# Small loads on two queues with x first, and expert weights loaded in twelve pieces between context tiles

**Profile.** How to read it: one execution, slowest core, us unless ns; L and a number is a source line. 1 busy time by engine, 2 the same in 40 slices (tenths; PEclk the granted TensorE clock), 3 DMA queues, 4 the chain that set the end, 5 groups by cost and what they waited for, 6 DMA issues and landing times.

```text
span 2137.9 us, 51836 instructions
## 1 busy us (share of the span) xinstructions
PE 1779.4 (83%) x15020; PEld 1325.0 (62%) x15020; DVE 1605.6 (75%) x4841; ACT 861.8 (40%) x2285; POOL 1015.3 (47%) x1504
## 2 busy tenths in 40 slices
PE   4969999920278866999999999999999999999997
PEld 3858888810167764666666666666666666666663
DVE  2777888858921116788888888888888888888874
ACT  2867888800033323333333333333333333333321
POOL 3323333310043335365665665665665665665554
PEclk9979999955589985999999999999999999999999
DMA  4000000010054631011011010110111011010000
GB/s 155 17 15 20 25 23 21 26 35 0 23 61 79 85 52 36 15 23 20 17 22 20 17 22 20 17 22 20 17 22 20 17 22 20 17 22 18 8 5 6
DMA packets 91182, 58.75 MB, mean 27 GB/s; under 512 B 16768, under 2 KB 82688, under 8 KB 91136
## 3 DMA queue, kind: packets, MB, share of 16 engines
q1 hardware_dynamic: 84480, 44.57, 7.2%
q0 software_dynamic: 6656, 13.64, 6.6%
HBM read 44.28 MB, written 13.89 MB: 27 GB/s over the span
## 4 chain that ended last, share of the span: by engine, by line
PE 54%; DVE 23%; issue 9%; DVEq 6%; DMA 3%; ACT 2%; POOL 1%; SPq 1%; POOLq 0%; ACTq 0%
PE psP L1584 13%; PE psO L1428 11%; PE psR L1420 7%; PE psS L1412 4%; DVE xsT L1083 4%; PE psR L1685 4%; PE psS L1547 3%; DVE arena L1093 2%; DMA rows_in<-h_rows,token 2%; ACT pT L1240 2%; DVE arena L925 2%; PE psR L1557 2%; PE psO L1557 1%; PE psP L1480 1%; PE psS L1606 1%
## 5 line engine op out<-in xcount | busy, mean ns | idle before, releaser
L1584 PE MATMUL psP<-w,xsT 128*128 128x384 f16 x3072 | 544.2, 327 | 1.8 <-issue 1.8
L1584 PEld LDWEIGHTS psP<-w,xsT 128*128 128x128 f16 x3072 | 295.3, 98 | 174.9 <-issue 6.1
L1240 ACT COPY pT<-psR 128x512 f32<-128x512 f32 x256 | 151.8, 593 | 460.1 <-PE psR L1420 460.1
L708 POOL TENSOR_TENSOR arena<-arena 128x512 f32<-128x512 f32 x192 | 249.6, 1300 | 91.9 <-DVE arena L1093 69.8
L1428 PE MATMUL psO<-vx,pT 128*64 128x18 f32 x4096 | 241.9, 215 | 1.5 <-ACT pT L1240 1.4
L1428 PEld LDWEIGHTS psO<-vx,pT 128*64 128x64 f32 x4096 | 229.1, 141 | 5.3 <-issue 1.5
L1685 PE MATMUL psR<-wo,aoT 128*128 128x512 f32 x256 | 142.4, 638 | 72.4 <-DVE arena L1093 39.0
L678 POOL TENSOR_TENSOR root<-veps,powr 128x3 f32<-128x3 f32 x70 | 62.0, 886 | 278.1 <-DVE veps L1174 277.9
L655 POOL DMA_INDIRECT rows_in<-h_rows,token x80 | 75.7, 946 | 246.8 <-DVE token L1042 144.6
L1420 PE MATMUL psR<-ident,es 128*128 128x128 f32 x1024 | 171.0, 292 | 19.4 <-ACT pT L1240 13.7
L772 DVE TENSOR_REDUCE mx<-psS 128x16 f32<-128x1024 f32 x128 | 156.5, 1223 | 19.3 <-PE psS L1412 12.7
(11 more groups left out here) (296 smaller groups left out, 3576.3 us busy)
## 6 DMA issues: line engine op xcount, KB each, us to landing
ctok<-in_ctx_dram SPq DMA_DIRECT2D x128, 64.0 KB, 1.8
vdup<-in_ctx_dram SPq DMA_DIRECT2D x128, 64.0 KB, 2.3
expert_rows<-rows_out SPq DMA_DIRECT2D x40, 128.0 KB, 2.0
h_rows<-hres SPq DMA_DIRECT2D x32, 128.0 KB, 1.8
arena<-in_L_ffn_W_dram SPq DMA_DIRECT2D x16, 256.0 KB, 4.2
out_dram<-result SPq DMA_DIRECT2D x64, 64.0 KB, 1.7
fetched<-expert_rows,fetch_row POOLq DMA_INDIRECT x128, 3.6
rows_in<-h_rows,token POOLq DMA_INDIRECT x80, 4.5
```

Source lines behind the costliest of these rows:

```text
L708: pool.tensor_tensor(z[:, 0:4, :], z[:, 0:4, :], z[:, 4 * c:4 * c + 4, :], ALU.add).then_inc(z_half, 1)
L1240: act.copy(pT[:, b].rearrange("p g k -> p (g k)"), psR[:, :]).then_inc(pT_sb, 1)
L1584: w = pe.matmul(psP[:, 0:3 * DM], xsT[:, buffer, x_part, e, :], w16[:, w_part, e, :], start=(e == 0 and part == 0), stop=(e == E1 - 1 and ...
```

**Timings so far.**

- median of 3 runs: 2127.72 us (2124.17 to 2130.78)
- profiled execution: 2139.8 us, span 2137.9 us
- PE busy: 1779.4 us (83%)
- DVE busy: 1605.6 us (75%)
- POOL busy: 1015.3 us (47%)
- ACT busy: 861.8 us (40%)
- HBM traffic: 44.28 MB read, 13.89 MB written

**Task.**

```python
x = x + jnp.tanh(g_xattn[0]) * _L0_xattn_ref(_layernorm(x, axis=-1), ctx_1024, ctx_1024, L0_xattn_Wq, ...)
x = x + jnp.tanh(g_ffn[0]) * _L0_ffn_ref(_layernorm(x, axis=-1), L0_ffn_Wr, L0_ffn_br, L0_ffn_W1, ...)
x = x + jnp.tanh(g_xattn[1]) * _L1_xattn_ref(_layernorm(x, axis=-1), ctx_1024, ctx_1024)
x = x + jnp.tanh(g_ffn[1]) * _L1_ffn_ref(_layernorm(x, axis=-1), L1_ffn_sim_matrix, L1_ffn_gates,
                                         L1_ffn_q_proj, L1_ffn_k_proj, L1_ffn_v_proj, L1_ffn_o_proj)
```

**Patch.** The first four tiles of x are issued ahead of the small loads. SyncE issues every second small load, and ScalarE the other eight, at the head of its program. The q, k and v weights are no longer loaded whole behind x: each is cut into four pieces of four experts (256 KB), and two of the twelve pieces follow each of the context tiles 2 to 7. VectorE waits for the twelve pieces where it waited for three loads.

```diff
             for s in LOOPED:
                 sp.sem_inc(s, C)
-            for dst, src in LOADS:
+            sp.dma_start(xres[:, 0:4, :], x_d[:, 0:4, :]).then_inc(x_in, 16)
+            for dst, src in LOADS[0::2]:
                 sp.dma_start(dst, src).then_inc(loads, 16)
-            sp.dma_start(xres[:, 0:4, :], x_d[:, 0:4, :]).then_inc(x_in, 16)
...
             sp.wait_ge(x_in, 16)
             sp.dma_start(xres[:, 4:T, :], x_d[:, 4:T, :]).then_inc(x_in, 16)
-            for e3, w in enumerate((q_proj, k_proj, v_proj)):
-                sp.dma_start(wqkv[:, :, e3, :], w.rearrange("e c h -> c e h")).then_inc(w32_in, 16)
+
...
             LATE = 4
-            for k in range(LATE):
-                for j in range(2):
-                    load_ctx(None, 2 * k + 2 + j)
+            PIECES = [(wqkv[:, e:e + 4, t, :], w.rearrange("e c h -> c e h")[:, e:e + 4])
+                      for e in range(0, E1, 4) for t, w in enumerate((q_proj, k_proj, v_proj))]
+            for i in range(2 * LATE):
+                load_ctx(None, i + 2)
+                for dst, src in PIECES[2 * i:2 * i + 2]:
+                    sp.dma_start(dst, src).then_inc(w32_in, 16)
...
-                dve.wait_ge(w32_in, 48)
+                dve.wait_ge(w32_in, 192)
...
         def _(act):
+            for dst, src in LOADS[1::2]:
+                act.dma_start(dst, src).then_inc(loads, 16)
             act.wait_ge(loads, 16 * len(LOADS))
```

**After the run.** Change in run time: -0.3%.

The kernel after takes 2123.40 us (median of 12 runs, 2117.43 to 2127.80) against 2129.78 us before (12 runs, 2124.17 to 2134.17), measured side by side. The ratio is 0.997, interval 0.9957 to 0.9983. That is 6.4 us less, between 3.6 and 9.2 us.

What follows compares the result with a forecast made beforehand. After the start and the third context tile's arrival, a fixed round of TensorE work per tile was taken to bound the first stage, so early gains last: 2127.7 - 2.9 - 2.6 = 2122.2 us, range 2117 to 2126.5.

Steps and rivals of the forecast that it cites:

- The start: VectorE's begin: gated by GpSimd's constants once the small loads come sooner, near 15.95 us, 2.9 us earlier.
- The wait for the third context tile: TensorE's 2.45 us stand behind three weight loads goes when the tile follows x's large load; 2.6 us in the sum.
- The slow side: Pieces hold context tiles back: 2.45 us lost on each of six tiles, time about 2137 us; slower given 0.04.
- The noise: Whole time: three earlier runs spread over 6.6 us, so faster by over 0.3% (0.38) and same (0.58) are both near.

Runs made afterwards that it cites:

- the first experiments: Against before: start alone 2123.80 us, pieces alone 2127.13 us, start alone plus output weights ahead of the third context tile 2130.80 us, before unchanged 2132.64 us.

**Why the prediction was right, and the step that was wrong.**

**Main cause.** The kernel became 6.4 us faster (2129.78 to 2123.40 us, 3.6 to 9.2 by the interval) because the early loads reach VectorE and TensorE sooner. VectorE starts 3.0 us earlier, at 15.87 us, and TensorE's 2.45 us wait for the third context tile is gone, so that this tile is transposed at 35.80 us in place of 41.46: 5.7 us. The new start gives all of this by itself: with x issued first and the small loads on two queues, but the weights whole, the kernel took 2123.8 us. The stages behind keep nearly all of the gain. In two executions whose clock ran alike the kernel after is 5.3 us ahead at the next value products (39.28 against 44.56 us), 5.0 at the first load of the experts' weights, behind the first pass and the routing (530.4 against 535.4) and 4.7 at the end of the span (2122.1 against 2126.8).

**Size and range.** Forecast were 2122 us and a gain of 5.5 us, just short of 0.3%. Measured were 2123.4 us and 6.4 us, with 5.7 us seen directly at the third tile. The interval of 3.6 to 9.2 us cannot tell these apart, so the forecast is borne out by places in the trace and not by the total.

**The start, right.** The forecast was that GpSimd's constants, not the loads, would gate VectorE, near 15.95 us and 2.9 us earlier. The trace names GpSimd as the releaser at 15.87 us. ScalarE, which waits for the small loads alone, went on at 15.42 us, so faster constants on GpSimd alone would have brought only some 0.4 us more here.

The Trainium skill, page "DMA: Bandwidth & Descriptors", section "Issuing engines are not separate DMA queues", says that transfers started from several engines share the same DMA engines, and that a second issuer only saves the sequencer's time. On the saving the runs agree: with two queues alone, eight issues left SyncE's queue and the first tiles of x went out 15.03 - 11.45 = 3.6 us earlier. They also landed in 3.9 us in place of 4.5, so that the large load of x, which waits for them there, went out 19.59 - 15.43 = 4.2 us earlier.

**The wait for the third context tile, right in size and wrong in cause.** The forecast credited 2.6 us to the new order, the tile ahead of the weights and the weights in pieces. With the start changed alone and the three weight loads whole and still ahead of the tile, the kernel took 2123.8 us, as good as the whole change (2123.4), and the tile was transposed at 35.81 us without a wait. The step that failed is that it took the weights' place in the queue as the only lever. The sum already had the large load of x going out near 13 us instead of 19.59, but did not carry this forward to what follows it: what stands behind it comes earlier too (the third context tile was issued at 29.83 us in place of 35.76, 5.9 us earlier), while the tile is needed only 3.0 us earlier. The 2.9 us between them cover a 2.45 us wait. The pieces alone, with the old start, took the wait away as well (transposed at 38.86 us, kernel 2127.1 us). Either half removes the same wait once, so their gains do not add. That the forecast's sum came out near all the same is luck in this step: it counted one of two remedies, and two pay as much as one. The wait was also worth a little less than the 2.6 us put in: with the pieces alone the value products behind the tile begin 2.2 us earlier (42.34 against 44.57).

**The large load's head start has two sources.** It waits for the first tiles of x to land, and for its turn in the queue. With x issued first but all small loads in one queue the turn came last and it went out at 16.63 us; with two queues and x behind them it waited for x and went out at 15.43; with both, at 13.38. The wait for the context tile was 0.52, 1.32 and 0 us, against 2.45. The first is short although the load went out last, because with all small loads in one queue VectorE starts at 18.67 us and the tile is wanted some 3 us later. With a fourth 1 MB array put ahead of the tile the wait was back at 3.10 us and the kernel at 2130.8 us, level with before in the median and 2.35 us ahead of it at the third tile.

**The slow side, named and absent.** The fear was that pieces would hold context tiles back. They land 3 us after issue and two of them take the queue about 1 us of a tile's round; no transpose of a context tile waited for its load in the first 90 us; the last piece was issued at 54.95.

**The noise, put too small.** The forecast took the 6.6 us spread of three runs as its measure. Over 35 runs beside the first experiments the unchanged kernel ranged from 2120.93 to 2136.32 us, 15.4 us. The 15.8 us between the first profiles of before and after are mostly this: a second profile of the unchanged kernel was 11.1 us shorter than the first, 5.9 of it before the experts' weights are loaded and 5.0 in the experts.

**What to carry to other kernels.**

When a change moves a large load forward, shift everything queued behind it before pricing any other remedy for the same wait: two remedies for one wait pay once. Put ahead the small transfer on whose landing the next large issue waits. The pieces buy slack that this kernel does not use: the third context tile is issued at 22.89 us with them and at 29.83 us without, where it lands at 35.5 us with 0.3 us to spare. When whole times differ by less than their spread, compare kernels at a mark inside the execution, ahead of the stretches in which the clock varies.

**What the runs showed that was not expected.**

The moment at which TensorE turns fast at the start is not a property of the code. In two executions of the unchanged kernel the same 32 value products, beginning at 44.57 and 44.56 us, took 3.20 and 2.09 us; where fast they take 1.8. The granted clock reads 1.00 in the windows from 36 us on, also for the slow ones, so in this early stretch the duration of a repeated matmul tells more than that column.

At the pause behind tile 15, where VectorE splits the weights, the granted clock fell to half at 138.1 us and rose to full at 168.8 us in one execution of the unchanged kernel; in the other it fell at 133.9 and rose at 157.8 us. So the stretch at half clock lasted 30.7 us in one and 23.9 in the other. The Trainium skill, page "TensorE: Matmul & The Clock Gate", section "Part 1: The HAM clock gate (the "warmup" mystery)", says that the activity monitor runs free of the kernel's start, so that the point of the rise depends on where the first matmuls fall, and puts its variation at about 500 ns. The two executions agree that the point moves while the code stays the same, but not on the size: their stretches at half clock differ by 6.8 us. What sets the point, no run here shows.

With the small loads on two queues ScalarE issued its eight between 0.81 and 4.59 us, all before SyncE's first issue at 6.17 us. No run moved more of the loads to ScalarE.
